# K's copy in DRAM laid out by part, row, pair and key, and read back in two transfers per half

### What is the reference?

```python
kh = _split_heads(k @ wk + bk)                 # k: (16, 361, 256), 16 heads of 16
qh = _split_heads(q @ wq + bq)                 # q: (16, 100, 256)
logits = jnp.einsum('bhqd,bhkd->bhqk', qh, kh) / jnp.sqrt(jnp.asarray(DEPTH, jnp.float32))
logits = logits + mask * -1000000000.0
attn = jax.nn.softmax(logits, axis=-1)
out = jnp.einsum('bhqk,bhkd->bhqd', attn, vh)
```

### What does the change do?

The DRAM tensor is declared as (buffer, half, part, row in the pair, pair, key), so that the rows of one (part, row) for the four pairs lie together. The store of a part writes its 128 rows into that order. A read takes both parts of a half at once, 64 partitions, and is done twice, for the upper and the lower 64 partitions of k4. The count that the semaphore of the reads is compared with goes from four to two transfers per half. The buffer index s, the waits and the order of the issues stay.

```diff
-        SPREADS = DC * 4 * 16
+        SPREADS = DC * 2 * 16
...
-                rows, pairs = slice(o * P, (o + 1) * P), slice(o * P // PAIR, (o + 1) * P // PAIR)
+                pairs = slice(o * P // PAIR, (o + 1) * P // PAIR)
...
                 for part in range(2):
-                    sp.dma_start(k_parts[s, part, rows], k_sb[:, part, o].bitcast(F32)).then_inc(k_stored, 16)
+                    sp.dma_start(k_parts[s, o, part].rearrange("r t k -> t r k"), k_sb[:, part, o].bitcast(F32)
+                                 ).then_inc(k_stored, 16)
...
-                for m, part in enumerate((0, 1, 0, 1)):
-                    sp.dma_start(k4[m * PAIR:(m + 1) * PAIR, s, pairs, 0:KEYS].bitcast(F32),
-                                 k_parts[s, part, rows].rearrange("(t r) k -> r t k", r=PAIR)
-                                 ).then_inc(k_loaded[s], 16)
+                for m in range(2):
+                    sp.dma_start(k4[2 * PAIR * m:2 * PAIR * (m + 1), s, pairs, 0:KEYS].bitcast(F32),
+                                 k_parts[s, o].rearrange("m r t k -> (m r) t k")).then_inc(k_loaded[s], 16)
...
-        k_parts = nc.dram_tensor("k_parts", (2, 2, D, KEYS), F32, kind="Internal").ap()
+        k_parts = nc.dram_tensor("k_parts", (2, DC, 2, PAIR, P // PAIR, KEYS), F32, kind="Internal").ap()
```

### Where does the old version spend its time?

How to read it: one execution, slowest core, us unless ns; L and a number is a source line. 1 busy time by engine, 2 the same in 40 slices (tenths; PEclk the granted TensorE clock), 3 DMA queues, 4 the chain that set the end, 5 groups by cost and what they waited for, 6 DMA issues and landing times. The chain is left out here.

```text
span 1321.7 us, 18823 instructions
## 1 busy us (share of the span) xinstructions
PE 998.9 (76%) x5264; PEld 663.7 (50%) x5265; DVE 806.2 (61%) x1563; ACT 537.8 (41%) x1382; POOL 567.8 (43%) x356
## 2 busy tenths in 40 slices
PE   6377687768757677798898998998304999999930
PEld 2133343334323334577777777777302777766630
DVE  3779888978996993577677767677500211122136
ACT  3365435536532440365555555555101333333321
POOL 0569987998899792121221311321062000000036
PEclk9698898879988888899999989899656999999975
DMA  3911210320123003656556556456551111001013
GB/s 108 342 43 50 100 62 2 124 100 2 63 111 109 0 25 80 156 132 158 140 136 163 134 141 162 117 136 160 168 188 51 32 36 32 32 32 36 28 56 106
DMA packets 97404, 127.29 MB, mean 96 GB/s; under 512 B 29012, under 2 KB 88808, under 8 KB 97240
## 3 DMA queue, kind: packets, MB, share of 16 engines
q1 hardware_dynamic: 87336, 115.72, 30.3%
q0 software_dynamic: 4096, 6.57, 1.8%
q10 hardware_dynamic: 5936, 4.57, 1.0%
HBM read 97.33 MB, written 29.49 MB: 96 GB/s over the span
## 5 line engine op out<-in xcount | busy, mean ns | idle before, releaser
L833 PE MATMUL y_ps<-hb,ident 128*128 128x400 f32 x512 | 234.8, 598 | 141.6 <-POOL hb L490 116.6
L483 POOL TENSOR_TENSOR hb<-w,Bs 128x800 f32<-128x800 f32 x128 | 255.0, 2016 | 46.9 <-DVE w L742 46.9
L833 PEld LDWEIGHTS y_ps<-hb,ident 128*128 128x128 f32 x512 | 107.2, 223 | 256.0 <-POOL hb L490 154.9
L596 ACT ACTIVATE dA<-w,decay 128x400 f32<-128x400 f32 x256 | 142.1, 588 | 197.3 <-DVE hb L717 138.0
L1130 ACT ACTIVATE prob<-prob,nmx 100x361 f32<-100x361 f32 x256 | 150.6, 590 | 141.8 <-DVE nmx L1209 141.8
L1196 DVE CUSTOM_DVE_ANT_0 prob<-s_ps,early 100x361 f32<-100x361 f32 x256 | 126.1, 530 | 60.3 <-PE s_ps L1338 57.6
L1658 POOL DMA_INDIRECT hT<-ye,from_slot x32 | 32.6, 1018 | 279.1 <-DMA ye<-y_sb 269.7
L490 POOL TENSOR_TENSOR hb<-hb,Cs 128x800 f32<-128x800 f32 x64 | 127.5, 1993 | 47.5 <-DVE hb L709 47.1
L1091 POOL COPY inv_wide<-inv 100x512 f32<-100x512 f32 x16 | 9.8, 611 | 277.8 <-DVE inv L1217 277.8
L709 DVE TENSOR_TENSOR_SCAN dA<-dA,hb 128x800 f32<-128x800 f32 x64 | 116.2, 1815 | 14.5 <-ACT dA L596 11.4
L709 DVE TENSOR_TENSOR_SCAN hb<-dA,hb 128x800 f32<-128x800 f32 x64 | 116.0, 1813 | 5.8 <-POOL hb L483 5.2
(11 more groups left out here) (209 smaller groups left out, 1518.6 us busy)
## 6 DMA issues: line engine op xcount, KB each, us to landing
k<-k_parts SPq DMA_DIRECT2D x136, 180.5 KB, 3.6
Bs<-bc_rows SPq DMA_DIRECT2D x16, 800.0 KB, 4.2
Cs<-bc_rows SPq DMA_DIRECT2D x16, 800.0 KB, 6.1
k_parts<-k_sb SPq DMA_DIRECT2D x68, 180.5 KB, 3.1
w<-in_L_ffn_W SPq DMA_DIRECT2D x16, 512.0 KB, 4.8
w<-in_L_ffn_W SPq DMA_DIRECT2D x8, 1024.0 KB, 11.9
q<-q_parts SPq DMA_DIRECT2D x68, 100.0 KB, 3.6
early<-in_ctxT SPq DMA_DIRECT2D x18, 361.0 KB, 4.8
```

The lines of the kernel that those rows point to most:

```text
L483: pool.tensor_tensor(hb[:, V % HB_RING], du[:, q % 2, half(gp)], Bs[:, n].unsqueeze(1).to_broadcast([P, HALF, QT]), ALU.mult).then_inc(dbu ...
L596: ins = act.activation(dA[V % 2][:, i * QT:(i + 1) * QT], delta[:, q % 2, g], ACT.Exp, scale=decay[:, g, n:n + 1])
L833: ins = pe.matmul(y_ps[i][:, 0:QT], ident[:], hb[:, V % HB_RING, i], start=(n == 0), stop=(n == STATES - 1))
```

### What were the times without the change?

| what | before |
|---|---|
| median of three runs | 1319.23 us |
| the profiled execution, its own time | 1323.39 us |
| its span in the profile | 1321.7 us |
| mean granted TensorE clock (share of full speed) | 0.885 |
| TensorE busy (matmul) | 998.9 us, 76% |
| VectorE busy | 806.2 us, 61% |
| ScalarE busy | 537.8 us, 41% |
| reads k<-k_parts | 136 of 180.5 KB, 3.6 us to landing |
| stores k_parts<-k_sb | 68 of 180.5 KB, 3.1 us to landing |
| context loads early<-in_ctxT | 18 of 361 KB, 4.8 us to landing |

### Faster or slower?

The edit cost 11.3% of the run time.

The changed kernel takes 1471.68 us (1467.33 to 1476.49) where the kernel before takes 1323.22 us: the ratio is 1.1132, 95% interval 1.11 to 1.1164. It is slower by 148 us.

The account below looks back on a forecast made before the run. The prediction took TensorE to set the attention stage's pace, stopping once per sequence for K. Earlier reads would gain 0.2 to 0.4 us a sequence, 16 times, 3 to 6 us: 1,315 us, range 1,304 to 1,323 us.

Parts of the forecast that it names:

- its scattered target costs nothing: Store of K: keeps 128 rows and two issues; its target, scattered by 5,776 bytes, is priced at nothing.
- two reads in place of four: Reads of K: last read issued 0.87 us sooner, landing at 4.4 us instead of 4.8; gain 0.2 to 0.4 us a sequence.
- The slow case that the prediction named: Reads of K: double transfers land after 4.8 us, last one 0.4 us later, scattered stores add; about 1,326 us; slower 0.14.
- The hope that four adjacent rows would be read faster: Reads of K: lines together in DRAM might move faster; then the whole stop could go, time near 1,300 us.
- priced a later K one for one: TensorE's stop for K: an earlier last read shortens the sequence nearly one for one, up to about 1.4 us.
- The stop for K was on the path that sets the end: Attention stage: TensorE's stop for K, once per sequence, lies on that path; fifteen stops cost 20.6 us.
- the bytes did not change: Reads of K: the bytes stay the same, as do the 1,444-byte rows that end in the tile.
- a burst of reads is held by its data more than by its issues: Reads of K: DMA engines are nine tenths busy through both bursts, so data holds them more than issues.

### Why was the prediction wrong?

**The step that failed.** The prediction said that the store keeps its 128 rows and two issues and that its scattered target costs nothing. It looked at the addresses; they indeed cost nothing that shows. It did not look at the order in which the pattern walks them. The prediction put the price of the new target at nothing and gave no row for it; the runs put it at 118 to 129 us. The store's DRAM side now has the four pairs outermost, and with that a store leaves 4 small packets instead of 16: by the author's estimate it runs on 4 DMA engines instead of 16. A pair of stores moves at some 94 GB/s instead of 340 and holds the reads back by 3.8 us for the first half and about 4 us for the second. TensorE's stop for K, once per sequence, grows from about 1.5 to 8.5 us. This is the main cause of the slowdown, shown from both sides: with the store cut into four transfers of 32 rows to the very same addresses the changed kernel fell from 1471.7 to 1353.2 us, and in the old layout with nothing changed but the store's outermost count (4 instead of 128, by one row of padding after every 32) the time rose to 1448.2 us beside 1319.3 (a single execution). The number of engines is estimated from the packets, at one small packet for each engine: a pair of stores has 8 small ones in place of 32, and over the run the changed kernel has 1904 packets fewer, as 68 stores on 12 engines fewer and 68 reads fewer on 16 make. With 128 or 32 rows outermost on the DRAM side a store has 16 small packets, with 4 outermost it has 4; other counts of a store were not tried, and no run shows why the count decides it.

**The reads, a term with the wrong sign.** The prediction took two reads in place of four for a gain of 0.2 to 0.4 us a sequence: an issue of 0.41 us and a landing of 4.0 us, both borrowed from one load of the context of the same size. The reads of K measured 0.60 us and 4.7 us. The last one therefore lands at 5.3 us after the first issue, not at 4.4; before it was 4.9 us. With the reads changed alone, and the store writing 128 adjacent rows as before (the scores are then of wrongly paired rows, with the same work), the kernel took 1353.5 us against 1319.3, that is 34 us slower (ratio 1.0232, 1.0174 to 1.0291). The slow case that the prediction named, double transfers landing after 4.8 us, came true in the landing and in the 0.4 us by which the last one is later; its price, 0.4 us sixteen times or some 7 us, was too low by 27 us. The hope that four adjacent rows would be read faster fell also: four reads of adjacent rows cost 1.9% by themselves; they land in 3.6 us as before, and their issues take 0.59 us each in place of 0.43. The two losses do not add up exactly: 129 us by the store alone and 34 us by the reads alone make 163, and the change cost 148.

**What was left out: the clock.** The prediction priced a later K one for one. The traces show a second payment. In the changed kernel the granted clock falls to 0.50 within the stop and stays there for some 8 us of work after it; the same 24 matmuls with V take 2.23 us then and 1.31 us later. Filling 18 useless matmuls into the stop raised the mean clock of the attention stage from 0.81 to 0.97 and gave back 28 us in time (48 us by the ratios to the kernel before, which was 1.3% slower on that chip), with the reads of K as long after their stores as in the changed kernel. From the first scores of a sequence to the next store of K it is 9.0 us on average before, 10.9 us in the changed kernel, and 9.0 us again with the stop filled. About a fifth of the 148 us, by the ratios a third, is thus the clock's; the rest is K's lateness.

In the kernels whose reads alone were changed, where the stop grew by only 0.6 to 0.9 us a sequence, TensorE's busy time also rose, by 20 to 29 us; with four reads of adjacent rows, for instance, by 19.6 us beside 9.4 us more of idling. A sequence took 1.9 to 2.5 us longer in them, and 1.1 to 1.4 us of that lie between the first scores and the next store of K, where the clock is low: over the second to the sixth us after the first scores it was 0.50 to 0.64 in 41 of 42 sequences. That the clock makes up more than half of their loss, 27 to 34 us, is read from these sums and was not tried by a run of its own.

**What held, and how far.** The stop for K was on the path that sets the end, and the bytes did not change. That a burst of reads is held by its data more than by its issues held only in part: in the kernel with four reads of adjacent rows, where only the issues grew, the first scores came 6.1 us after the second reads' first issue, before 5.7 us.

### What carries over to other kernels?

When a DRAM copy is laid out anew, write down the outermost count of the DRAM side of each transfer that touches it, the one that writes as well as the one that reads; here a count of four in place of 128 took a pair of stores from some 340 to some 94 GB/s and from 32 small packets to 8. Look in the trace of a store for its busy share and its small packets before its bytes. And where TensorE already stops for a transfer, do not price a delay one for one: here 8.5 us of idling were followed by some 8 us at a granted clock of 0.50.

### What did the runs show of the hardware that was not expected?

- The issue of a transfer had more than one price here. On SyncE's queue a read of 32 partitions with rows 46 KB apart took 0.43 us, one of 32 partitions with its four rows adjacent 0.59 us, one of 64 partitions with rows apart 0.61 us, one of 64 partitions with rows adjacent 0.60 us; a store with 4 small packets took 0.52 to 0.54 us, one of the same size with 16 took 0.39 to 0.43 us.
- A stop longer by 0.6 to 0.9 us a sequence went with 1.9 to 2.5 us of time in the three kernels with the reads changed. From two to six us after the first scores of a sequence the granted clock was 1.00 in 8 of 14 sequences of the kernel before, and the next store of K followed the first scores after 8.2 to 8.6 us; in the three kernels with the reads changed it was 1.00 in only one of 42, and where it was 0.50 the store followed after 10.2 to 10.8 us. The kernel before shows the same price where its clock fell to 0.50, 10.6 us. Its stops were 0.2 to 1.9 us, those of the other three 1.4 to 3.6 us, and the length of the stop alone does not decide it: after 1.9 us the clock was 0.50 in the kernel before too, after 1.8 us also 1.00. One sequence of the kernel with four reads of adjacent rows, from the end of a stop of 1.94 us:

```profile
691.54:693.54 2.00, 1.53 (x9) 1.22 (x10) 0.81 (x2) 0.30 (x2) 0.00 (x0) 0.85 1.03 313
693.54:695.54 2.00, 2.00 (x24) 1.77 (x24) 0.72 (x5) 0.17 (x1) 1.03 (x2) 0.50 0.91 134
695.54:697.54 2.00, 2.00 (x11) 1.84 (x11) 1.00 (x4) 0.00 (x0) 1.32 (x2) 0.50 0.02 4
697.54:699.54 2.00, 2.00 (x9) 1.75 (x9) 1.68 (x4) 1.79 (x6) 2.00 (x2) 0.50 0.00 0
699.54:701.54 2.00, 2.00 (x12) 1.53 (x11) 0.62 (x5) 1.12 (x4) 1.48 (x1) 0.95 0.00 0
```

and of the kernel before, after a stop of 1.58 us:

```profile
726.37:728.37 2.00, 1.36 (x9) 1.06 (x10) 0.79 (x2) 0.80 (x4) 0.00 (x0) 1.00 0.96 286
728.37:730.37 2.00, 2.00 (x32) 1.82 (x32) 1.00 (x6) 0.01 (x1) 1.02 (x2) 1.00 0.73 138
```

Seven sequences from 610.77 to 797.92 us took 26.7 us each in the kernel with four reads of adjacent rows, eight from 604.52 to 800.45 us took 24.5 us each in the kernel before.
